# Attention rewritten: units of one head by 512 queries, score tiles of three banks, projections and feed-forward interleaved with the score tiles

### Which function is being tuned?

```python
x = (sequence - mean) / jnp.sqrt(var + EPS) * ln_gamma + ln_beta
q = _split_heads(x @ Wq.T + bq)          # k and v alike
scores = jnp.einsum('bhqd,bhkd->bhqk', q, k) / scale
scores = jax.nn.sigmoid(scores - mu) * jnp.exp(scores)
scores = scores / jnp.sum(scores, axis=-1, keepdims=True)
out = jnp.einsum('bhqk,bhkd->bhqd', scores, v)
out = out.transpose(0, 2, 1, 3).reshape(b, s, h * hd)
attn = out @ Wo.T + bo
# then
y = _layernorm(sequence + attn)
y_prev = y one token earlier (zeros before the first)
xr = mu_r * y + (1.0 - mu_r) * y_prev    # xk alike, with mu_k
r = sigmoid(xr @ W_r.T)
k_act = square(relu(xk @ W_k.T))
result = _layernorm(y + r * (k_act @ W_v.T))
```

### What does the change do?

The kernel is rewritten around one loop of numbered windows, one for each score tile. A piece of attention is now one head by 512 queries by a run of key blocks; the scores, one bank of 128 x 512 for each key block, are packed three to a tile of 128 x 1536 whatever piece they belong to, and two such tiles alternate. 16 heads x 4 query chunks x 64 key blocks are 4,096 banks, 1,366 tiles. The scores contract over 67 rows: 64 channels and three rows that add -mu, so one tile serves the tanh and the exponential without a bias. Two heads no longer share a TensorE pass by rows.

Everything else is cut into fills: a bank of output that TensorE makes in one or two steps, mostly of four matmuls, and VectorE evicts. A window's TensorE order is: scores of tile k, the fill steps planned there, values of tile k - 3. Transposes, K, Q and V of the first two head pairs run while the first tiles are attended; the projections of the later pairs come next, from normalised tokens stored in DRAM; then the single token before the core's own, without a pass of its own over padded tiles; then output projection, norms and feed-forward of query chunks 0 to 2. The chain of chunk 3 is left after the last tile. Statistics are taken with VectorE's batch-norm instructions and a Newton iteration. Attention outputs are kept unnormalised with their row of sums, stored to DRAM, and divided by the sums when the chunk is complete.

```diff
-def qt_widths(nq):
-    ws = []
-    rem = nq
-    while rem > 512:
-        ws.append(512)
-        rem -= 512
-    ws.append(rem)
-    return [ws[-1]] + ws[:-1]
...
-                        for p3 in range(NB):
-                            m1B_, s1B_ = qm1B + KS * p3, qs1B + KS * p3
-                            for k in range(KS):
-                                s.wait_ge(m1.sem, m1B_ + k + 1)
-                                s.wait_ge(s1.sem, max(0, s1B_ + k - WBUF + 1))
-                                sgl = 1024 * (k % 2)
-                                srcv = st_ps[:, sgl:sgl + 1024].rearrange(
-                                    "p (h w) -> p h w", h=2)[:, :, 0:W]
-                                ac.inc(s.activation(
-                                    tbuf[k % WBUF][:].rearrange("p (h w) -> p h w", h=2)[:, :, 0:W],
-                                    srcv, AF.Tanh, bias=mubc[:], scale=0.5))
-                                a2.inc(s.activation(
-                                    ebuf[k % WBUF][:].rearrange("p (h w) -> p h w", h=2)[:, :, 0:W],
-                                    srcv, AF.Exp, bias=ln2b[:], scale=1.0))
...
+    def make_pieces(self):
+        for g in range(4):
+            for h in range(4):
+                for c in range(g):
+                    self.add_piece(h, c, 4 * g, 4, 1)
+                self.add_piece(h, g, 0, 4 * g + 4, 0)
+        self.qend = [len(self.pieces)]
+        for blk0, n, part in ((16, 8, 1), (24, 8, 1), (32, 16, 1), (48, 16, 2)):
+            for h in range(4):
+                for c in range(QC):
+                    self.add_piece(h, c, blk0, n, part)
+            if blk0 != 16:
+                self.qend.append(len(self.pieces))
+        self.end1 = len(self.pieces)
+        order = []
+        for p in range(2, 8):
+            for h in (2 * p, 2 * p + 1):
+                for c in range(3 if p < 4 else 2):
+                    order.append((h, c))
+        for h in range(8, 16):
+            order.append((h, 2))
+        for h in range(4, 16):
+            order.append((h, 3))
+        for h, c in order:
+            self.add_piece(h, c, 0, 64, 3)
+        self.w1 = self.pieces[self.end1].tile0 + 6
...
+    def place(self, kind, a, steps, rel, bank=None, pack=False):
+        w = max(rel, self.cur if pack else self.cur + 1)
+        tail = w >= self.NT + 4
+        if bank is None:
+            bank = 0
+            if tail:
+                bank = 1 + self.rot
+                self.rot = (self.rot + 1) % 6
+        f = Fill(len(self.fills), kind, a, steps, bank, self.on_bank.get(bank, -1))
+        self.on_bank[bank] = f.i
+        self.fills.append(f)
+        self.fid[(kind,) + a] = f.i
+        for s in range(steps):
+            if not pack and not tail:
+                while w < self.NT and self.ends[w] and self.ends[w][0] >= self.end1:
+                    w += 1
+            f.wins.append(w)
+            self.pe[w].append((f.i, s))
+            if not pack and not tail:
+                w += 1
+        self.cur = f.wins[-1]
+        self.ev[self.cur].append(f.i)
+
+        return self.cur
...
+    def make_groups(self):
+        P = self.place
+        frm = 5
+        for g in range(2, NG):
+            w = frm
+            for t in range(4 * g, 4 * g + 4):
+                for hf in range(2):
+                    w = self.misc("st", (t, hf), 0.62, w)
+            nw = self.misc("nw", (g,), 1.3, w + 1)
+            tfree = max(f.wins[-1] for f in self.fills if f.kind == "T")
+            base = max(nw, tfree)
+            for i in range(4):
+                self.pool[base + 1 + i].append(("nm", 4 * g + i))
+                if g + 1 < NG:
+                    self.sp[base + 2 + i].append(("x", 4 * g + 4 + i))
+            frm = base + 5
+            for j in range(4):
+                P("T", (g, j), 1, base + 5)
+                self.budget[self.cur] -= 0.9
+            self.sp[self.cur + 1].append(("xst", g))
+            for kind, a in (("K", (0, g)), ("Q", (0, g)), ("V", (0, g, 0)), ("V", (0, g, 1)), ("K", (1, g)),
+                            ("Q", (1, g))):
+                if kind != "Q" or g < 4:
+                    P(kind, a, 2, 0)
+                    self.budget[self.cur] -= 0.9
+            self.lastuse[g] = self.cur
+            self.xfill[g] = len(self.fills) - 1
...
+        self.kst_of, self.vst_of = {}, {}
+        for p in range(2, 8):
+            for g in range(NG):
+                wl = self.lastuse[n - 2] + 1
+                self.sp[wl].append(("xld", n, "xn", g))
+                self.xl[("xn", p, g)] = n
+                rel = wl + 4
+                P("K", (p, g), 2, rel)
+                self.budget[self.cur] -= 0.7
+                self.add_kst(p, g)
+                if g < 4:
+                    P("Q", (p, g), 2, rel)
+                    self.budget[self.cur] -= 0.7
+                    self.add_kst(p, 16 + g)
+                if p in (2, 4):
+                    for j in range(2 if p == 2 else 4):
+                        P("V", (p, g, j), 2, rel)
+                        self.budget[self.cur] -= 0.8
+                    self.vst_of[(p, g)] = len(self.vst)
+                    self.sp[self.cur + 1].append(("vst", len(self.vst)))
+                    self.vst.append((p, g))
+                if g == 3:
+                    P("q1", (p,), 1, 0)
+                self.lastuse[n] = self.cur
+                self.xfill[n] = len(self.fills) - 1
+                n += 1
+            if p + 2 < 8:
+                self.pool[self.cur + 1].append(("wk", p + 2))
...
+    def make_chunk(self, c):
+        P = self.place
+        last = c == QC - 1
+        mine = {p.h: p.i for p in self.pieces if p.c == c and p.part > 1}
+        late = 13 if last else 15
+        w0 = max(self.wA + 3, self.y_free, self.free_w(max(mine[h] for h in range(late + 1))) + 1)
+        wx = max(self.wA + 3, self.y_free)
+        for tb in range(4):
+            self.sp[wx].append(("x2", c, tb))
+        w = self.make_att(c, 0, late + 1, w0)
+        if last:
...
+    def pe_scores(e, k, qa):
+        if k == 0:
+            pe.wait_ge(s_ini, 4)
+            pe.wait_ge(s_mu, 1)
+            pe.wait_ge(s_xd, P.npro)
+        if k >= 2:
+            pe.wait_ge(s_e, k - 1)
+        for j, bi in enumerate(P.tile(k)):
+            pi, b = P.banks[bi]
+            p = P.pieces[pi]
+            if pi < P.end1:
+                pe.wait_ge(s_xd, fno("Q", p.h // 2, p.c) + 1)
+                pe.wait_ge(s_xd, fno("K", p.h // 2, b // 4) + 1)
+                if b >= 16:
+                    pe.wait_ge(s_ini, 5)
+            else:
+                ld = P.kv_of[(pi, b // 16)]
+                pe.wait_ge(s_kv[ld % NKV], 32 * (ld // NKV + 1))
+                pe.wait_ge(s_q[P.qn[pi] % 8], 16 * (P.qn[pi] // 8 + 1))
+            qs = P.q_of[pi]
+            rhs = qb[0:67, qs, :] if qs < 8 else qa[0:67, qs - 8, :]
+            mm = e.matmul(ps[k % 2][:, 512 * j:512 * j + 512],
+                          kq[0:67, kv_slot(p, b), 128 * (b % 16):128 * (b % 16) + 128],
+                          rhs, start=True, stop=True)
+        mm.then_inc(s_s, 1)
+
+    def pe_values(e, k):
+        pe.wait_ge(s_w, k + 1)
+        for j, bi in enumerate(P.tile(k)):
+            pi, b = P.banks[bi]
+            p = P.pieces[pi]
+            if b == p.blk0:
+                pe.wait_ge(s_oe, pi)
+            if pi < P.end1:
+                pe.wait_ge(s_xd, fno("V", 0, b // 4, b % 4 // 2) + 1)
+            mm = e.matmul(ops[0:65, :], vq[:, kv_slot(p, b), b % 16, 0:65],
+                          ew[:, k % RT, 512 * j:512 * j + 512],
+                          start=(b == p.blk0), stop=(b == p.blk0 + p.n - 1))
+            if b == p.blk0 + p.n - 1:
+                mm.then_inc(s_o, 1)
+
...
+        elif f.kind in ("K", "Q"):
+            p, g = f.a
+            if p < 2:
+                n = g
+                pe.wait_ge(s_xd, fno("T", g, 3) + 1)
+            else:
+                n = P.xl[("xn", p, g)]
+                pe.wait_ge(s_xt[n % 2], 16 * ((n - NG) // 2 + 1))
+            if f.kind == "K":
+                w = wks[:, p % 3]
+                pe.wait_ge(s_wk[p % 3], 16 * (p // 3 + 1))
+            else:
+                w = wqs[:, p % 2]
+                pe.wait_ge(s_wq[p % 2], 16 * (p // 2 + 1))
+            for cb in range(4 * s, 4 * s + 4):
+                mm = e.matmul(out, w[:, cb, :], xnt[:, n % 2, cb, :], start=(cb == 0), stop=(cb == 7))
+            if s == 1:
+                mm.then_inc(s_xf, 1)
...
+    def dve_weights(v, k):
+
+        n = 512 * len(P.tile(k))
+        dve.wait_ge(s_e, k + 1)
+        v.scalar_tensor_tensor(ew[:, k % RT, 0:n], tt[:, k % RT, 0:n], 1.0, ew[:, k % RT, 0:n],
+                               op0=AX.add, op1=AX.mult).then_inc(s_w, 1)
+
...
+    def act_tile(e, k):
+        n = 512 * len(P.tile(k))
+        act.wait_ge(s_s, k + 1)
+        e.activation(tt[:, k % RT, 0:n], ps[k % 2][:, 0:n], AF.Tanh, scale=0.5)
```

(308 more changed lines are left out.)

2414 lines of the change are left out of this document (1017 added, 1397 removed), and 6 rows, old and new, of tables (P, TAILSEQ).

### What does the profiler show before the change?

The page is one execution under the profiler, slowest core; times in us unless marked ns, Lnnn a source line. Parts: engine busy times, 40 slices in busy tenths (PEclk is TensorE's granted clock), DMA queues, the critical chain, the costliest instruction groups (busy, mean ns, idle before and its releaser), DMA issues.

```text
span 6605.4 us, 68606 instructions; the slowest of 8 cores (6588.0 to 6605.4 us)
## 1 busy us (share of the span) xinstructions
PE 4670.5 (71%) x15170; PEld 1234.7 (19%) x15252; DVE 3408.8 (52%) x3706; ACT 4762.6 (72%) x5797; POOL 837.6 (13%) x1540
## 2 busy tenths in 40 slices
PE   3687887767777777777777677777767777775544
PEld 0232335521111111111111111111111111111212
DVE  2112122356666665666666566666656666665342
ACT  0333435779999986999999599999959999993111
POOL 2234443210000000000000000000000000000111
PEclk7899996555555556555555655555565555556777
DMA  6223223421111111111111111111111111111211
GB/s 215 91 57 94 83 84 105 120 59 30 31 31 32 32 36 38 31 31 31 31 32 41 33 32 32 30 32 32 35 39 32 32 32 30 32 32 31 67 61 64
DMA packets 182632, 332.78 MB, mean 50 GB/s; under 512 B 37354, under 2 KB 119274, under 8 KB 182260
## 3 DMA queue, kind: packets, MB, share of 16 engines
q0 software_dynamic: 73664, 185.17, 9.1%
q1 hardware_dynamic: 108596, 143.22, 7.9%
HBM read 277.39 MB, written 50.86 MB: 50 GB/s over the span
## 4 chain that ended last, share of the span: by engine, by line
ACT 48%; PE 18%; DVE 13%; issue 12%; DMA 5%; POOL 3%; ACTq 0%; DVEq 0%; SPq 0%; POOLq 0%
ACT tbf L862 35%; ACT ebf L865 11%; DVE wbf L979 5%; PE pr_ps L1290 3%; POOL vd L512 3%; PE o_ps L963 2%; PE st_ps L931 2%; PE ktp L531 2%; DMA ktd<-ktev 2%; DMA vd<-vev 2%; DVE dinvb L996 1%; PE o_ps L967 1%; PE pp L1089 1%; PE pjp L479 1%; PE ktp L564 1%
## 5 line engine op out<-in xcount | busy, mean ns | idle before, releaser
L979 DVE SCALAR_TENSOR_TENSOR wbf<-tbf,ebf 128x1024 bf16<-128x1024 bf16 (+1 forms) x2560 | 2591.7, 1013 | 1811.2 <-ACT ebf L865 1741.7
L862 ACT ACTIVATE tbf<-st_ps,mubc 128x1024 bf16<-128x1024 f32 (+1 forms) x2560 | 2949.0, 1152 | 346.0 <-PE st_ps L935 213.7
L865 ACT ACTIVATE ebf<-st_ps,ln2b 128x1024 bf16<-128x1024 f32 (+1 forms) x2560 | 2957.1, 1155 | 0.0
L963 PE MATMUL o_ps<-wbf,vbx 128*65 128x512 bf16 (+1 forms) x2560 | 1326.4, 518 | 1142.8 <-DVE wbf L979 1107.9
L967 PE MATMUL o_ps<-wbf,vbx 128*65 128x512 bf16 (+1 forms) x2560 | 1376.5, 538 | 0.0
L931 PE MATMUL st_ps<-qt_sb,ktb 64*128 64x512 bf16 (+1 forms) x2560 | 1298.7, 510 | 82.2 <-ACT ebf L865 74.0
L935 PE MATMUL st_ps<-qt_sb,ktb 64*128 64x512 bf16 (+1 forms) x2560 | 1314.2, 516 | 0.0
L895 POOL DMA_DIRECT2D ktb<-ktd x640 | 343.1, 536 | 4355.5 <-PE st_ps L935 4278.8
L963 PEld LDWEIGHTS o_ps<-wbf,vbx 128*65 128x65 bf16 x2560 | 334.2, 131 | 2214.1 <-issue 2185.3
L931 PEld LDWEIGHTS st_ps<-qt_sb,ktb 64*128 64x128 bf16 x2560 | 253.6, 100 | 1702.5 <-issue 1677.5
L501 DVE CAST vev<-pjp 128x512 bf16<-128x512 f32 x128 | 88.5, 691 | 641.1 <-PE pjp L483 483.9
(11 more groups left out here) (192 smaller groups left out, 2430.6 us busy)
## 6 DMA issues: line engine op xcount, KB each, us to landing
vbx<-vd SPq DMA_DIRECT2D x640, 132.0 KB, 2.1
ktb<-ktd POOLq DMA_DIRECT2D x640, 128.0 KB, 2.3
xg<-xkv SPq DMA_DIRECT2D x64, 512.0 KB, 7.2
vd<-vev POOLq DMA_DIRECT2D x512, 33.0 KB, 4.3
ktd<-ktev POOLq DMA_DIRECT2D x128, 128.0 KB, 2.1
woh_sb<-wos POOLq DMA_DIRECT2D x80, 128.0 KB, 2.7
xq<-xkv SPq DMA_DIRECT2D x16, 512.0 KB, 5.8
wch<-wrs POOLq DMA_DIRECT2D x32, 256.0 KB, 3.1
```

The costliest lines, as they stand in the source:

```text
L862: ac.inc(s.activation(tbuf[k % WBUF][:].rearrange("p (h w) -> p h w", h=2)[:, :, 0:W], srcv, AF.Tanh, bias=mubc[:], scale=0.5))
L865: a2.inc(s.activation(ebuf[k % WBUF][:].rearrange("p (h w) -> p h w", h=2)[:, :, 0:W], srcv, AF.Exp, bias=ln2b[:], scale=1.0))
L963: tn.matmul(o_ps[par][0][0:65, 0:W], vb[c2 % 4][:, 132 * j:132 * j + 65], wbuf[k2 % WBUF][:, 0:W], start=(k2 == 0), stop=(k2 == KS - 1))
L979: s1.inc(v.scalar_tensor_tensor(vw(wbuf[k % WBUF][:]), vw(tbuf[k % WBUF][:]), 1.0, vw(ebuf[k % WBUF][:]), op0=AX.add, op1=AX.mult))
```

### How fast was the old version?

| what | value |
|---|---|
| median of 3 runs | 6581.24 us (6579.97 to 6585.23) |
| profiled execution: span of the slowest core | 6605.4 us |
| ScalarE busy | 4762.6 us (72%) |
| TensorE busy (matmuls) | 4670.5 us (71%) |
| VectorE busy | 3408.8 us (52%) |
| mean granted TensorE clock of that core | 0.601 |
| chain that ended last, by engine | ACT 48%, PE 18%, DVE 13%, issue 12%, DMA 5% |

### Did it help?

The kernel now needs 34.4% less time.

The changed kernel takes 4318.32 us (median of three, 4315.03 to 4324.58), against 6581.24 us: a ratio of 0.6565, with a 95% interval of 0.6553 to 0.6576. The profiled execution spans 4316.7 us on its slowest core (6605.4 before), with ScalarE busy for 3725.8 us (4762.6) and a mean granted clock of 0.848 (0.601).

A forecast was written before the change was run, and what follows sets the result against it. The prediction took ScalarE to bound the kernel: 3,920 us of tiles, an opening of about 60 and an end of about 170 make 4,150 us; 270 us of waiting for TensorE lead to 4,420 us, between 4,160 and 4,900.

The forecast's parts named there:

- an opening of 60 us: Before the score tiles: an opening of about 60 us, added to the time for the tiles.
- 3,920 us of ScalarE on score tiles: Score tiles: 1,366 tiles at 2.87 us each, two activations of about 1.44 us, are 3,920 us.
- 270 us of ScalarE waiting for TensorE: Among the tiles: the fuller TensorE costs ScalarE some 0.2 us a window, 270 us.
- an end of 170: After the last tile: chunk 3's end takes about 170 us.
- work that stood alone now runs behind the score tiles: Whole kernel: the one-query pass, the serial projections and the per-pass epilogues go as stretches of their own.
- The time of an activation: ScalarE on score tiles: 512 more columns cost about 0.43 us over 1.008, so 1536 columns about 1.44 us.
- TensorE's clock, somewhere between the levels: Among the tiles: the fuller TensorE holds a clock between 0.52 and 0.93, costing ScalarE some 0.2 us a window.
- Windows without a fill: TensorE among the tiles: a window without a fill needs 2.4 us at clock 0.52 and fits in 2.87.
- windows with fills: TensorE among the tiles: a window with a step of four needs 4.0 us at 0.52, doesn't fit; 2.1 at full does.
- VectorE's load on average: VectorE among the tiles: about 1.8 us for a join plus evictions, below 2.87 us a window on average.
- The way to the other side: Fill windows: clock stays 0.52, some 900 each wait about 2 us more, about 6,900 us in all; slower had chance 0.02.

### Why the prediction came out nearly right, and which terms were off

The forecast was 4,420 us, between 4,160 and 4,900; the kernel takes 4,318. Its sum was an opening of 60 us, 3,920 us of ScalarE on score tiles, 270 us of ScalarE waiting for TensorE, and an end of 170. Measured: 52, about 3,690, 412, and 145; about 20 us of the span lie between these terms. ScalarE's tiles were put 230 us too high and its waits 142 too low, so two errors cancel for the larger part; that the total came within 102 us is partly luck.

**The main cause: work that stood alone now runs behind the score tiles.** This step was right. Before, ScalarE worked for about 4,130 us on score tiles of 1024 columns. The other 2,475 of 6,605 us were 1,042 us of projections, 321 of a pass with a single query, 545 of feed-forward, about 290 of waits for the epilogues between the passes, and 275 in which ScalarE waited inside a pass (the third column of numbers, in us):

```profile
L862 ACT ACTIVATE tbf<-st_ps,mubc 128x1024 bf16<-128x1024 f32 x2048 | 2811.4, 1373 | 275.0 <-PE st_ps L935 170.0 <-DVE wbf L979 104.9
```

Now the tiles take ScalarE about 3,690 of 4,317 us, and 627 are left outside, 412 of them waits between tiles. So about 1,850 of the 2,288 us between the two profiled spans come from there, and about 440 from cheaper tiles. Two runs show some 1,050 us of the first part directly. With the projections of six head pairs set apart from the tiles, the kernel took 655 us longer; ScalarE sat idle for 661 us at one place and the rest of its idle time stayed as it was. With the output projection and feed-forward of three query chunks moved behind the last tile it took 396 us longer: by the profiles 549 more at the end, less the 161 us that they cost among the tiles. The rest is read from the two traces and not run by itself: the projections of the first two pairs, the single query's pass, which is gone (321 us), and work that became cheaper besides, as the four chunks' ends took 694 us when set apart, against some 830 of epilogues and feed-forward before.

**The time of an activation was over-sized.** The forecast took 0.61 us for 512 columns and 1.008 us for 1024 from the kernel before, and so 1.44 us for 1536; measured was 1.33. Every activation it read had a bias tile as operand, and the rewrite dropped that operand, as the scores carry -mu in three extra rows. With tiles of zeros put back as bias, an activation took 1.42 us, ScalarE was busy for 236 us more, and the kernel took 151 us more. The Trainium skill has this in "ScalarE: Activation LUTs", under "What ACT_TABLE_LOAD costs": each pointer operand of 128 x 1 adds about 93 ns to an activation. The runs agree: 1.42 - 1.33 us here, and 1.008 - 0.92 at 1024 columns, between two kernels that differ in more than the bias. With tiles of two banks and no bias ScalarE was busy for 3,835 us, 110 more than with three. Its time on score tiles alone was then about 4,130 us before, 3,800 with two banks and no bias, 3,926 with three banks and a bias, and 3,690 with neither. So of the 440 us the dropped operand is the larger part, 236 to 330 us, and the wider tile the smaller, 110 to 205, by which of the two is counted first; the 330 may hold other differences between the kernels. The kernel with two-bank tiles took 272 us more, because ScalarE also idled 175 us more. Most of that (111 us) lies where chunks 0 to 2 run, and TensorE waited 58 us more for VectorE's joins; which of the run's changes made it was not settled.

**The idle time was put down to the wrong thing.** The forecast said that TensorE's clock, somewhere between the levels, would cost ScalarE 0.2 us a window. The clock did settle between, at 0.85 on average. Windows without a fill fitted even at a low clock, as the forecast had it: with three chunks moved behind the last tile, windows with hardly a fill ran at 0.70 and ScalarE was busy for 999.5 of 1,000 us; with tiles of two banks a stretch without fills ran at 0.52 and ScalarE was busy for 500 of 500. But windows with fills mostly fitted too: from 1010 to 2600 us, where 2,299 of 5,796 matmuls are a fill's, the clock was 0.95 and ScalarE idled 20 of 1,590 us. The 412 us lie elsewhere: 200 in the first 900 us of tiles, 55 in one wait for a load of stored tokens, 138 where chunks 0 to 2 run, and some 20 between. The 138 went to nothing when these chunks were moved; there TensorE waited some 160 us for VectorE, its joins above all (69.4 us). The first 200 are mostly VectorE's: pieces are short there, the value bank is single, and TensorE, in a fixed order, stops until VectorE has emptied it (126 us) or joined a tile (40 us). Leaving out 88 additions of partial sums brought the idle time of that stretch to 146 us and the kernel down by 70 us; leaving out the token statistics as well brought it to 50 us and the kernel down by 158 in all. With the statistics gone, GpSimd's normalised tokens, which need them, came in time too (TensorE's waits for them fell from 43.4 to 4.0 us), and how much of the gain is theirs no run shows. What a higher clock would have saved in these two stretches, at 0.81 and 0.79, no run shows. The forecast had looked at VectorE's load on average (a join of 1.8 us in a window of 2.87, measured 1.77) and not at when, between two joins, it gets to an eviction.

**The way to the other side was far off.** The forecast's way to a slower kernel, about 6,900 us, had the clock stay at 0.52 and each window with fills also lose about 2 us to a wait. In the stretch from 1010 to 2600 us the clock was 0.95, and all of ScalarE's waits there came to 20 us.

### What carries over to other kernels?

When one engine sets the pace of a long stage, price the change by what it takes out of the stages in which that engine idles; here that was four fifths of the gain. Before a duration is scaled to another width, see that the operands stay the same: here one dropped operand saved ScalarE at least 236 us, and tiles half again as wide at most 205. An engine that is free on average can still hold up another that waits for it in a fixed order, so look at where in the window its answer is due.

### What was not expected of the hardware?

A bias tile costs an activation 0.09 us at 1536 columns (1.33 against 1.42), and the difference at 1024 is the same (0.92 against 1.008), though there it is between two kernels and the bias was not tried by itself. And TensorE stayed at its lower level while its records covered 488.7 of 500 us, with scores over 67 rows and values into 65 columns only (tiles of two banks, granted clock 0.52). With tiles of three banks and nearly the same forms alone it was granted 0.70, its records covering 810.5 of 1,000 us, and 0.95 where they covered 1341 of 1590 us and projections over all 128 rows and columns ran among them. What decides between these was not tried.
